# Layer norm written straight to its kept place, a straight-line TensorE loop, and film transposes one step later in a linear-attention block

## The chip, the cores and the metric

One core of a Trainium2 chip runs the whole kernel. The metric is the device time of one execution in microseconds (us), the median of several runs. The engines are named PE (TensorE: matmuls and transposes), DVE (VectorE), ACT (ScalarE), POOL (GpSimd) and SP (SyncE, which here only issues DMAs).

## The reference, cut to what matters

Two batches of 2048 rows with 512 columns, 16 heads of 32 columns:

```
z = layernorm(x)                        # per row
q = softmax over a head's 32 columns of (z*ns + nb) @ Wq + bq
k = softmax over the 2048 rows of (z*ns + nb) @ Wk + bk, masked rows -inf
v = (z*ns + nb) @ Wv + bv, masked rows 0
y = q @ (k^T v), per head
scale, shift = split(silu(emb) @ film_W + film_b)     # "film": one pair per batch
h = layernorm(y) (own scale and bias) * (1 + scale) + shift
out = x + silu(h) @ Wo + bo
```

Everything is float32. Projections are made of three rounded-operand matmuls, high*high + high*low + low*high, so most operands exist as a "high" and a "low" part.

## The kernel before

**Tiling.** Rows go in 16 tiles of 128 per batch. `z32`, `k32` and `eq` keep a whole batch (128 x 16 x 512) in on-chip memory, and slots of them that are free at a given time are lent to other things: `z32` 4 and 5 hold the normalized y (`yn`) and the film rows, 6 and 7 the silu output (`s32`), 8 and 9 the residual (`xb`), 14 and 15 the output tiles (`ob`), 10 to 13 the transposed Gram matrix (`gT`).

**Stages, per batch.** Stage 1 takes x tile by tile: SP loads it to one of two slots of `xs` (L230), DVE takes mean and variance (L711, L713), POOL the inverse root (L355, L357), DVE normalizes in place (L718), PE transposes the result (L1109 by way of L1118), ACT writes its high part (L500), DVE its low part (L724), and PE projects k and q. DVE adds the bias to k and q and keeps the running maximum of k in `colbuf` (L730, L740, L747); q's softmax goes DVE maximum (L750), POOL shift (L362), ACT exponential (L510), DVE sum and reciprocal (L754, L758), POOL scaling (L367), PE transpose, ACT keep (L515). ACT also copies the normalized x from `xs` to `z32` (L505, `z_keep`), since stage 2 needs all of it. Stage 2 is the Gram product of z with exp(k). Stage 3 forms the 512 x 512 attention matrix in blocks (`attn_part`, L1275), scales it (`R32`, named attnT in the profile, L1016 and L1019), multiplies it with q (`attend`, L1326), and takes y through layer norm (L1024, L1026, POOL L426 and L428, L1031), transposes, silu (L673) and the output projection.

**What sets the order.** There is no planner. Each engine has its instruction order written out, and semaphores join them: `wait_ge(s, n)` holds an engine until `s` has counted to `n`. What stands behind a waiting instruction on its engine waits too. In the steady part of stage 1 DVE, ACT, POOL, SP and PE each run a hardware loop of two tiles per round (`Fori`); on PE it is L1205, for tiles 4 to 11.

**Around the edits.** SP's load of tile i (L250 to L253) waits until tile i-2 has been transposed and copied. In batch 0 ACT does at i == 3, behind that step, the rounding of the output weights (`high_parts("o")`, L485), and POOL subtracts in two pairs to get their low parts (L341). In DVE's order, ahead of its loop in batch 0, stand five small instructions that split the embedding (L864 to L870); the first steps of the loop come behind them. Between L1301 and L1314 PE closes the Gram matrix and forms the attention blocks; in batch 0 it transposes the film rows (8 transposes, L1309) between `attn_part(1)` and `attn_part(2)`. DVE turns them into two coefficient tiles in five small instructions (L992 to L1004) before it scales the attention matrix.

```
p1_step on ACT:  zT_high(i+1); exp_q(i-1); eT_keep(i-2); z_keep(i+2)
p1_step on PE:   transpose_z(i+1); project_k(i); transpose_e(i-2); project_q(i)
dve_step:        stats(i+2); zT_low(i+1); normalize(i+2); k_and_sums(i); q_out(i)
```

Of the kernel before, what the change touches and what calls it, by code (L numbers as in the profile page):

```python
# [34 lines left out]
def cond_block(nc, x, emb, mask, ns, nb, wq, bq, wk, bk, wv, bv, wf, bf, fs, fb, wo, bo, out):  # L35
# [13 lines left out]
    with ExitStack() as ctx:  # L49
# [79 lines left out]
        def y_bank(u):  # L129
# [19 lines left out]
        mv_ready, ve_s, rstd_ready, z_ready, z_kept, te_kept = (  # L149
            sem(n) for n in ("mv_ready", "ve_s", "rstd_ready", "z_ready", "z_kept", "te_kept"))  # L150
# [69 lines left out]
        def z_at(b, i, u):  # L220

            return z32[:, i, :] if b and isinstance(i, int) and i < 2 else xs[:, u, :]
# [5 lines left out]
        def _(sp):  # L228
# [232 lines left out]
        def _(act):  # L461
# [32 lines left out]
            for b in range(B):  # L494
# [22 lines left out]
                if b == 0:  # L517
                    zT_high(0, 0)
                    high_parts("k")
                    z_keep(0, 0)  # L520
                    zT_high(1, 1)
                    z_keep(1, 1)
# [3 lines left out]
                    z_keep(2, 0)  # L526
# [6 lines left out]
                    z_keep(3, 1)  # L533
                else:

                    act.wait_ge(yn_ready, n0)
                    z_keep(2, 0)
                    zT_high(2, 0)
                    exp_q(0, 0)
                    z_keep(3, 1)  # L540

                def p1_step(i, u):
# [108 lines left out]
                def next_zT(i):  # L651
# [3 lines left out]
                    for half, signal in enumerate((z_kept, zTh_ready)):  # L655
                        cols = slice(half * C // 2, (half + 1) * C // 2)
                        a.activation(zT_h[:, i, cols, :],
                                     PS[:, 4 + i, half * D // 2:(half + 1) * D // 2].rearrange("p (c t) -> p c t", t=P),
                                     ACT.Copy).then_inc(signal, 1)
# [36 lines left out]
        def _(dve):  # L696
# [6 lines left out]
            def stats(b, i, u):  # L703
# [7 lines left out]
                v.bn_stats(bst[:, slot, :], z_at(b, i, u))  # L711
# [71 lines left out]
            for b in range(B):  # L783
# [58 lines left out]
                if b == 0:  # L842
# [27 lines left out]
                    v.tensor_copy(emb_hl[:, :, 3, :], emb_wide[:, :, 0, :]).then_inc(emb_s1, 1)  # L870
                with dve.Fori(2 if b == 0 else 1, TILES // 2 - 2) as pair:
# [115 lines left out]
                if b == 0:  # L987


                    dve.wait_ge(filmT, 1)  # L990
                    fT = PS[:, 5, 0:2 * C * 2 * B].rearrange("p (c k b) -> p c k b", k=2, b=B)
                    v.tensor_tensor(filmT_s[:, :, :], fT[:, :, 0, :],  # L992
                                    bf_c.unsqueeze(2).broadcast_to([P, 2 * C, B]), ALU.add).then_inc(film_out, 1)
                    dve.wait_ge(film_out, 1)
# [413 lines left out]
```

## Time and profile before

| | us |
|---|---|
| median of 3 runs | 482.76 (482.69 to 482.9) |
| the profiled execution, its own time | 482.92 |
| its span, first to last instruction | 481.2 |
| PE busy | 456.6 (95% of the span) |
| DVE, POOL, ACT busy | 342.0, 276.8, 233.6 |

The busy time of an engine is the sum of its recorded instructions, overlaps counted once. The gap between PE's busy time and the span is where PE stood still. What lies between the span and the execution's own time (1.7 us) is start and end outside the recorded instructions. A row of the timeline gives start and duration in us, engine, line, operation, output<-inputs, and in brackets how long the engine had stood idle and who released it.

### The profile page before, as it was taken

To read this page: it belongs to the slowest core of one execution; us is meant where nothing else is said; L and a number is where in the kernel's file an instruction comes from. 1 tells how busy PE (TensorE), PEld (TensorE's weight loads), DVE (VectorE), ACT (ScalarE), POOL (GpSimd) and SP (SyncE) were. 2 spreads that over 40 slices of the span, in tenths; PEclk is the share of its full clock that TensorE was granted. 3 is DMA by queue.
4 is the path that set the end of the run, shared out by engine and by line. 5 is a ranking of instruction groups with operands and counts; after the bars stand their busy time and mean duration, and the time that the engine had idled before them with its cause. 6 is when DMAs were issued, how large, how long until landed. Compare 5 with 4: busy or idle time off the path is not lost. (4 is left out here: it accounts for less than half of the span.)

```text
span 481.2 us, 7587 instructions
## 1 busy us (share of the span) xinstructions
PE 456.6 (95%) x2334; PEld 373.5 (78%) x2334; DVE 342.0 (71%) x604; ACT 233.6 (49%) x455; POOL 276.8 (58%) x320
## 2 busy tenths in 40 slices
PE   4988999999999997999999999999999999899996
PEld 2766788878777776888888878888788888788884
DVE  5779988886799845655665888888778762665553
ACT  5874333333677734555542333333265651745552
POOL 2466544441799611977783344444368980588772
PEclk9998999999999999999999999999999999999999
DMA  8801011100222410343441121111100000043333
GB/s 245 282 24 44 22 44 44 44 23 0 89 88 66 154 45 0 110 132 132 132 139 59 44 65 29 36 44 46 44 1 1 0 1 1 22 148 124 126 129 110
DMA packets 19398, 34.76 MB, mean 72 GB/s; under 512 B 2572, under 2 KB 2600, under 8 KB 19368
## 3 DMA queue, kind: packets, MB, share of 16 engines
q1 hardware_dynamic: 19352, 34.38, 22.2%
q8 instruction: 16, 0.26, 0.2%
q14 instruction: 14, 0.11, 0.1%
q10 hardware_dynamic: 16, 0.00, 0.0%
HBM read 25.99 MB, written 8.39 MB: 71 GB/s over the span
## 5 line engine op out<-in xcount | busy, mean ns | idle before, releaser
L673 ACT ACTIVATE z<-PS,filmB,filmA 128x128 f32<-128x128 f32 x128 | 48.9, 458 | 49.8 <-PE PS L1109 49.8
L367 POOL TENSOR_TENSOR exp_q<-exp_q,rq 128x512 f32<-128x512 f32 x26 | 27.3, 1051 | 65.9 <-DVE rq L758 65.9
L406 POOL TENSOR_TENSOR z_low<-z,z_high 128x512 fp32r<-128x512 f32 x32 | 45.7, 1432 | 27.5 <-ACT z_high L589 27.5
L1103 PE MATMUL PS<-Wo_high,ek_high 128*128 128x512 f32 x128 | 53.4, 417 | 1.6 <-DVE ek_low L1048 0.9
L510 ACT ACTIVATE exp_q<-eq 128x512 f32<-128x512 f32 (+1 forms) x32 | 20.2, 633 | 70.0 <-PE PS L1109 49.0
L1103 PE MATMUL PS<-Wk_high,zT_high 128*128 128x512 f32 x120 | 50.8, 423 | 0.1
L1103 PE MATMUL PS<-ek_high,z_high 128*128 128x512 f32 x128 | 50.8, 397 | 0.0
L1105 PE MATMUL PS<-Wo_high,ek_low 128*128 128x512 f32 x128 | 50.4, 393 | 0.0
L1040 DVE TENSOR_TENSOR z<-PS,z 128x512 f32<-128x512 f32 x32 | 22.1, 691 | 39.4 <-PE PS L1105 39.0
L1104 PE MATMUL PS<-Wo_low,ek_high 128*128 128x512 f32 x128 | 50.0, 391 | 0.0
L1105 PE MATMUL PS<-ek_high,z_low 128*128 128x512 f32 x128 | 50.0, 390 | 0.0
L1104 PE MATMUL PS<-ek_low,z_high 128*128 128x512 f32 x128 | 49.9, 390 | 0.0
L1103 PE MATMUL PS<-Wq_high,zT_high 128*128 128x512 f32 x120 | 49.8, 415 | 0.0
L1104 PE MATMUL PS<-Wk_low,zT_high 128*128 128x512 f32 x120 | 48.2, 402 | 0.0
L1105 PE MATMUL PS<-Wk_high,zT_low 128*128 128x512 f32 x120 | 48.2, 401 | 0.0
L1105 PE MATMUL PS<-Wq_high,zT_low 128*128 128x512 f32 x120 | 47.2, 393 | 0.0
L1104 PE MATMUL PS<-Wq_low,zT_high 128*128 128x512 f32 x120 | 46.8, 390 | 0.0
L434 POOL TENSOR_TENSOR ek_low<-z,ek_high 128x512 fp32r<-128x512 f32 x28 | 36.1, 1290 | 18.4 <-ACT ek_high L687 18.4
L442 POOL TENSOR_TENSOR z<-xs,bo_rows 128x512 f32<-128x512 f32 x32 | 41.2, 1289 | 2.3 <-DMA xs<-in_x 2.2
L412 POOL TENSOR_TENSOR k<-k,k_max_rows 128x512 f32<-128x512 f32 x28 | 40.1, 1436 | 0.0
L362 POOL TENSOR_TENSOR eq<-eq,q_max 128x512 f32<-128x512 f32 (+1 forms) x26 | 27.6, 1060 | 17.8 <-DVE q_max L750 17.8
L1326 PE MATMUL PS<-attnT,eq 128*128 128x128 f32 x256 | 34.2, 276 | 2.2 <-DVE attnT L1019 2.1
(152 smaller groups left out, 1084.9 us busy)
## 6 DMA issues: line engine op xcount, KB each, us to landing
xs<-in_x SPq DMA_DIRECT2D x62, 256.0 KB, 2.7
out<-z SPq DMA_DIRECT2D x32, 256.0 KB, 2.1
z<-in_L_cond_film_emb_W SPq DMA_DIRECT2D x16, 256.0 KB, 2.7
k<-in_L_cond_Wk SPq DMA_DIRECT2D x4, 256.0 KB, 5.6
k<-in_L_cond_Wq SPq DMA_DIRECT2D x4, 256.0 KB, 6.8
eq<-in_L_cond_Wv SPq DMA_DIRECT2D x1, 1024.0 KB, 7.4
eq<-in_L_cond_film_out_W SPq DMA_DIRECT2D x1, 1024.0 KB, 7.8
z<-in_x SPq DMA_DIRECT2D x2, 256.0 KB, 2.9
```

The lines of the kernel that those rows point to most:

```text
L362: g.tensor_tensor(heads(eq[:, i, :]), heads(eq[:, i, :]), per_head(qm[:, u, :]), ALU.subtract).then_inc(qsub_s, 1)
L367: g.tensor_tensor(heads(es[:, :]), heads(es[:, :]), per_head(rq[:, u, :]), ALU.mult).then_inc(en_ready, 1)
L406: g.tensor_tensor(z_l[:, i % RING, :], z32[:, i, :], z_h[:, i % RING, :].bitcast(F32), ALU.subtract).then_inc(zl_ready, 1)
L412: g.tensor_tensor(k32[:, i, :], k32[:, i, :], M_sb[:, :], ALU.subtract).then_inc(ks_ready, 1)
L434: g.tensor_tensor(ek_l[:, u, :], s32[:, u, :], ek_h[:, u, :].bitcast(F32), ALU.subtract).then_inc(sl_ready, 1)
L442: g.tensor_tensor(xb[:, u, :], xs[:, u, :], bo_b[:, :], ALU.add).then_inc(xb_ready, 1)
L673: a.activation(s32[:, u, cols], PS[:, T_BANK[u], cols], ACT.Silu, bias=filmB[:, c, b:b + 1], scale=filmA[:, c, b:b + 1]).then_inc(silu_rea ...
L1040: v.tensor_tensor(ob[:, u, :], PS[:, 5 + 2 * u, :], xb[:, u, :], ALU.add).then_inc(o_ready, 1)
L1103: nc.tensor.matmul(out_ps, lh, rh, start=start, stop=False)
L1104: nc.tensor.matmul(out_ps, lh, rl, start=False, stop=False)
L1105: return nc.tensor.matmul(out_ps, ll, rh, start=False, stop=stop)
L1326: last = nc.tensor.matmul(y_bank(u)[:, j, :], eq[:, i, j * P:(j + 1) * P], R32[:, j, :], start=True, stop=True)
```

## The change

It has three parts. (1) DVE's normalization reads `xs` and writes `z32[:, i, :]`, PE transposes from there, and ACT's copy `z_keep` is gone with its semaphore; SP's loads wait on the normalization alone; waits that protected lent slots of `z32` in batch 1 move from ACT to DVE, in front of DVE's loop; the first two transposed tiles of the next batch are kept by one ACT instruction each instead of two half-width ones. (2) PE's loop over tiles 4 to 11 is written out. (3) The film transposes move from before `attn_part(2)` to between `attend(0)` and `attend(1)`, and DVE's five film instructions from before the scaling of the attention matrix to behind the first statistics of y.

```diff
@@ sync
                 def load_p1(i, u):
-                    sp.wait_ge(t_done, n0 + i - 1)
-                    sp.wait_ge(z_kept, n0 + i - 1)
+                    sp.wait_ge(z_ready, n0 + i - 1)
                     load_x(b, i, u)
...
                 for i in range(2):
-                    sp.wait_ge(t_done, n0 + TILES)
-                    sp.wait_ge(z_kept, n0 + TILES)
+                    sp.wait_ge(z_ready, n0 + TILES)
                     load_x(b, i, i)
@@ scalar
-                def z_keep(i, u):
-                    act.wait_ge(z_ready, n0 + i + 1)
-                    a.activation(z32[:, i, :], xs[:, u, :], ACT.Copy).then_inc(z_kept, 1)
...
                 def p1_step(i, u):
...
                     eT_keep(i - 2, u)
-                    z_keep(i + 2, u)
                 for i in range(2, 6):
-                    if b == 0 and i == 2:
-                        act.wait_ge(nbsum_s, C - 1)
-                        act.wait_ge(cps_done, 1)
-                    if b and i == 2:
-                        act.wait_ge(ts_done, n0)
-                    if b and i == 4:
-                        act.wait_ge(sl_ready, b * (TILES - 1))
-                        act.wait_ge(o_ready, n0)
-                        for slot in range(2):
-                            act.wait_ge(out_st[slot], 8 * n0)
                     p1_step(i, i % 2)
...
-                    for half, signal in enumerate((z_kept, zTh_ready)):
-                        cols = slice(half * C // 2, (half + 1) * C // 2)
-                        a.activation(zT_h[:, i, cols, :], ...).then_inc(signal, 1)
+                    a.activation(zT_h[:, i, :, :], PS[:, 4 + i, :].rearrange("p (c t) -> p c t", c=C),
+                                 ACT.Copy).then_inc(zTh_ready, 1)
@@ vector
             def normalize(b, i, u):
                 slot = 2 + i if first_of_next(b, i) else u
                 dve.wait_ge(rstd_ready, b * TILES + i + 1)
-                v.tensor_scalar(z_at(b, i, u), z_at(b, i, u), mv[:, slot, 0:1], rstd[:, slot:slot + 1],
+                v.tensor_scalar(z32[:, i, :], x_at(b, i, u), mv[:, slot, 0:1], rstd[:, slot:slot + 1],
                                 ALU.subtract, ALU.mult).then_inc(z_ready, 1)
...
+                if b:
+
+                    dve.wait_ge(ts_done, n0)
+                    dve.wait_ge(sl_ready, b * (TILES - 1))
+                    for slot in range(2):
+                        dve.wait_ge(out_st[slot], 8 * n0)
                 with dve.Fori(2 if b == 0 else 1, TILES // 2 - 2) as pair:
...
-                if b == 0:
-                    dve.wait_ge(filmT, 1)
-                    ...
                 (scaling of the attention matrix, L1008 to L1019)
                 y_out(0, 0)
+                if b == 0:
+                    dve.wait_ge(filmT, 1)
+                    ...
                 y_norm(0, 0)
@@ tensor
-                transposes(4 + u, z_at(b, i, u)).then_inc(t_done, 1)
+                transposes(4 + u, z32[:, i, :]).then_inc(t_done, 1)
...
-                with pe.Fori(2, TILES // 2 - 2) as pair:
-                    for u in range(2):
-                        p1_step(pair * 2 + u, u)
+                for i in range(4, TILES - 4):
+                    p1_step(i, i % 2)
...
                 gram_block(j, 3, False, True).then_inc(g_done, 1)
-                if b == 0:
-                    for c in range(2 * C):
-                        last = nc.tensor.transpose(...film...)
-                    last.then_inc(filmT, 1)
                 attn_part(2)
                 attn_part(3)
...
                 attend(0, 0)
+                if b == 0:
+                    for c in range(2 * C):
+                        last = nc.tensor.transpose(...film...)
+                    last.then_inc(filmT, 1)
                 attend(1, 1)
```

`x_at` is the old `z_at` under a new name.

## Rows read from the trace of the kernel before

**Rows 1.** The page: busy us, share of the span and instructions of each engine.

```profile
PE 456.6 (95%) x2334; PEld 373.5 (78%) x2334; DVE 342.0 (71%) x604; ACT 233.6 (49%) x455; POOL 276.8 (58%) x320
```

**Rows 2.** The waits of PE: who for whom, us in total, times, longest us.

```profile
PE PS L1109 <- DVE xs L718: 7.9, 7, 2.1
PE PS L1109 <- DVE z L1031: 3.1, 2, 1.6
```

**Rows 3.** PE by windows: length, busy (instructions), granted clock, DMA share, GB/s.

```profile
62.40:68.80 6.40, 6.40 (x34) 1.00 0.14 41
268.70:275.10 6.40, 6.40 (x33) 1.00 0.13 41
```

**Rows 4.** The timeline of batch 0, 42 to 53 us, all engines.

```profile
42.25 0.54 DVE L718 TENSOR_SCALAR xs<-xs,mean_var,rstd 128x512 f32<-128x512 f32 x1
42.83 0.63 ACT L505 ACTIVATE z<-xs 128x512 f32<-128x512 f32 x1 [0.77 <-DVE xs L718]
...
43.37 2.18 ACT L485 ACTIVATE Wo_high<-eq 128x512 fp32r<-128x512 f32 x4
...
43.95 0.69 DVE L740 TENSOR_TENSOR colbuf<-colbuf,k 128x512 f32<-128x512 f32 x1
44.06 2.97 POOL L341 TENSOR_TENSOR Wo_low<-eq,Wo_high 128x512 fp32r<-128x512 f32 x2 [3.08 <-ACT Wo_high L485]
...
46.07 0.99 DVE L865 CAST emb_high_low<-emb_g 128x16 fp32r<-128x16 f32 x1
...
46.99 1.04 POOL L367 TENSOR_TENSOR exp_q<-exp_q,rq 128x512 f32<-128x512 f32 x1
...
47.10 0.97 DVE L867 TENSOR_TENSOR emb_high_low<-emb_g,emb_high_low 128x16 fp32r<-128x16 f32 x1
...
47.99 1.08 DVE L869 CAST emb_high_low<-emb_g 128x16 fp32r<-128x16 f32 x1
48.00 1.04 POOL L362 TENSOR_TENSOR eq<-eq,q_max 128x512 f32<-128x512 f32 x1
48.16 0.65 PE L1109 MATMUL PS<-ident,exp_q 128*128 128x128 f32 x4 [0.32 <-POOL exp_q L367]
...
48.99 0.16 DVE L870 CAST emb_high_low<-emb_zero 128x16 fp32r<-128x16 f32 x1
...
50.94 1.48 DVE L718 TENSOR_SCALAR xs<-xs,mean_var,rstd 128x512 f32<-128x512 f32 x1 [0.36 <-POOL rstd L357]
...
52.48 0.66 PE L1109 MATMUL PS<-ident,xs 128*128 128x128 f32 x4 [0.92 <-DVE xs L718]
```

**Rows 5.** The timeline of batch 0, end of stage 2 and start of stage 3.

```profile
180.36 0.40 PE L1105 MATMUL PS<-ek_high,z_low 128*128 128x512 f32 x1
180.69 0.57 PEld L1309 LDWEIGHTS PS<-ident,z 4*128 4x128 f32 x8 [0.36 <-issue]
...
183.36 0.42 DVE L1016 TENSOR_TENSOR attnT<-PS,k_max_rows 128x256 f32<-128x256 f32 x1 [1.12 <-PE PS L1275]
...
187.22 0.55 POOL L428 TENSOR_TENSOR rstd<-mean_var,half_pow 128x1 f32<-128x1 f32 x1
187.79 1.28 ACT L673 ACT_TABLE_LOAD   x1
...
189.36 0.46 ACT L673 ACTIVATE z<-PS,filmB,filmA 128x128 f32<-128x128 f32 x1 [0.29 <-PE PS L1109]
...
190.64 0.47 PE L1103 MATMUL PS<-Wo_high,ek_high 128*128 128x512 f32 x1 [0.42 <-DVE ek_low L1048]
```

**Rows 6.** The same place in batch 1, where there is no film work.

```profile
404.27 0.39 PE L1105 MATMUL PS<-ek_high,z_low 128*128 128x512 f32 x1
...
406.55 0.43 DVE L1016 TENSOR_TENSOR attnT<-PS,k_max_rows 128x256 f32<-128x256 f32 x1 [2.73 <-PE PS L1275]
```

**Rows 7.** DVE by lines (busy us, mean ns | idle before), and SP's last stores of batch 0.

```profile
L1031 DVE TENSOR_SCALAR z<-PS,mean_var,rstd 128x512 f32<-128x512 f32 x32 | 25.9, 810 | 7.8 <-POOL rstd L428 6.3
...
255.08 6.28 SPq L296 DMA_DIRECT2D out<-z  x2
```

More of the change, by code:

```diff
@@ L148, in cond_block @@
             sem(n) for n in ("mneg_s", "emb_ready", "film_row", "filmT", "film_ready"))
-        mv_ready, ve_s, rstd_ready, z_ready, z_kept, te_kept = (
-            sem(n) for n in ("mv_ready", "ve_s", "rstd_ready", "z_ready", "z_kept", "te_kept"))
+        mv_ready, ve_s, rstd_ready, z_ready, te_kept = (
+            sem(n) for n in ("mv_ready", "ve_s", "rstd_ready", "z_ready", "te_kept"))
         t_done, zTh_ready, zTl_ready = sem("t_done"), sem("zTh_ready"), sem("zTl_ready")
@@ L218, in x_arrived, with x_at @@
             eng.wait_ge(x_in[u], 16 * (b * LOADS + p4 * TILES // 2 + 1) + 8 * (i - u))
-        def z_at(b, i, u):
+        def x_at(b, i, u):
             return z32[:, i, :] if b and isinstance(i, int) and i < 2 else xs[:, u, :]
@@ L653, in next_zT @@
                     act.wait_ge(t_done, n0 + TILES + i + 1)
-                    for half, signal in enumerate((z_kept, zTh_ready)):
-                        cols = slice(half * C // 2, (half + 1) * C // 2)
-                        a.activation(zT_h[:, i, cols, :],
-                                     PS[:, 4 + i, half * D // 2:(half + 1) * D // 2].rearrange("p (c t) -> p c t", t=P),
-                                     ACT.Copy).then_inc(signal, 1)
+                    a.activation(zT_h[:, i, :, :], PS[:, 4 + i, :].rearrange("p (c t) -> p c t", c=C),
+                                 ACT.Copy).then_inc(zTh_ready, 1)
                 def silu(i, u):
@@ L710, in stats @@
                     x_arrived(dve, b, i, u, False)
-                v.bn_stats(bst[:, slot, :], z_at(b, i, u))
+                v.bn_stats(bst[:, slot, :], x_at(b, i, u))
                 dve.drain()
@@ L1051, in _ @@
                 y_out(0, 0)
+                if b == 0:
+                    dve.wait_ge(filmT, 1)
+                    fT = PS[:, 5, 0:2 * C * 2 * B].rearrange("p (c k b) -> p c k b", k=2, b=B)
+                    v.tensor_tensor(filmT_s[:, :, :], fT[:, :, 0, :],
+                                    bf_c.unsqueeze(2).broadcast_to([P, 2 * C, B]), ALU.add).then_inc(film_out, 1)
+                    dve.wait_ge(film_out, 1)
+                    v.tensor_tensor(filmT_s[:, :, :], filmT_s[:, :, :], fT[:, :, 1, :], ALU.add).then_inc(film_out, 1)
+                    dve.wait_ge(film_out, 2)
+                    v.scalar_tensor_tensor(out=filmA[:, :, :], in0=filmT_s[:, 0:C, :], scalar=1.0,
+                                           in1=fs_c.unsqueeze(2).broadcast_to([P, C, B]), op0=ALU.add,
+                                           op1=ALU.mult).then_inc(film_ready, 1)
+                    v.scalar_tensor_tensor(out=filmB[:, :, :], in0=filmT_s[:, 0:C, :], scalar=1.0,
+                                           in1=fb_c.unsqueeze(2).broadcast_to([P, C, B]), op0=ALU.add,
+                                           op1=ALU.mult).then_inc(film_out, 1)
+                    dve.wait_ge(film_out, 3)
+                    v.tensor_tensor(filmB[:, :, :], filmB[:, :, :], filmT_s[:, C:2 * C, :],
+                                    ALU.add).then_inc(film_ready, 1)
                 y_norm(0, 0)
@@ L1306, in _ @@
                 gram_block(j, 3, False, True).then_inc(g_done, 1)
-                if b == 0:
-                    for c in range(2 * C):
-                        last = nc.tensor.transpose(PS[:, 5, c * 2 * B:(c + 1) * 2 * B],
-                                                   film[:, c // C, (c % C) * P:(c % C + 1) * P],
-                                                   ident[0:2 * B, 0:2 * B])
-                    last.then_inc(filmT, 1)
                 attn_part(2)
@@ L1354, in _ @@
                 attend(0, 0)
+                if b == 0:
+                    for c in range(2 * C):
+                        last = nc.tensor.transpose(PS[:, 5, c * 2 * B:(c + 1) * 2 * B],
+                                                   film[:, c // C, (c % C) * P:(c % C + 1) * P],
+                                                   ident[0:2 * B, 0:2 * B])
+                    last.then_inc(filmT, 1)
                 attend(1, 1)
```

21 lines of the change are left out of this document (removed).

## The prediction

> **What bounds the kernel now.** I read the page first: PE is busy for 456.6 of 481.2 us [rows 1], so at most 24.6 us can be won by taking waits away, and an edit to another engine is worth something only where PE stands still for that engine. Next the waits of PE: the largest entry is its wait for the normalization, 7.9 us in 7 places; in stage 3 it waits twice for the first normalized y [rows 2]. Then the windows: in the steady part of stage 1 PE is busy for 6.40 of 6.40 us per tile, in batch 0 inside its loop as in batch 1 in the steps that are written out already [rows 3]. So in 16 looped steps nothing can be won, and the change must be judged at the places where PE waits. I went through these on the timeline, asking of each who released the releaser. Two places have something of this change in their chain: the last of these waits in batch 0 ahead of the loop's steady part [rows 4], and the film work [rows 5]. The other six waits for the normalization hang on DVE's own order and on POOL's inverse root, with no copy by ACT and no load in between.
>
> **Part 1, the copies.** Thirty ACT copies of 0.63 us go (16 in batch 0, 14 in batch 1). In the steady part they cost nothing: ACT is 49% busy [rows 1]. They matter once, in batch 0 behind tile 3. There ACT is free at 42.06, waits 0.77 us for the normalization of tile 5 to end, copies it, and only then, at 43.37, starts to round the output weights; POOL starts to subtract 0.69 later, at 44.06 [rows 4]. Without the copy rounding starts at 42.06, 1.31 us earlier, and POOL's first subtraction at about 42.75, as that normalization ends (42.25 + 0.54). What does the shift do? POOL's order behind it is: subtraction, subtraction, scaling of q (46.99), shift of q (48.00). DVE has meanwhile reached its five small embedding instructions. The last takes 0.16 us, but three of them last 0.99, 0.97 and 1.08 us, and each ends as POOL's current instruction ends (47.03, 48.03, 49.04) [rows 4]: in this trace such a DVE instruction waits until POOL's is done. So POOL's order sets when DVE gets to the statistics of tile 6, and with it the normalization at 50.94, for which PE waits 0.92 us until 52.48. With POOL ahead by about 1.25 us its two subtractions end near 45.8, scaling near 46.85 and shift near 47.85, since DVE has given the sum and the maximum that these need ahead of its small instructions, by 46.07. DVE's first small instruction starts at 46.07 as before and ends near 46.85, the second near 47.9, the third now finds POOL idle and takes some 0.16: DVE is through near 48.15 instead of 49.1. That is 0.95 us earlier, and so are the normalization (which meets the second pair of subtractions again and keeps its 1.48 us) and the transposes: 51.53 instead of 52.48. Is PE free then? It was idle from 52.48 - 0.92 = 51.56, and it loses another 0.32 us wait at 48.16 for the scaling of q, so it is free at 51.24. The term is **-0.95 us**. From there PE runs without a wait [rows 3] and DVE falls in step with it, so the gain is kept.
>
> The upper end of this term is all of both waits, 0.92 + 0.32 = 1.24. The lower end comes from the one DVE instruction that now falls into POOL's subtraction and did not before: the running maximum at 43.95 started 0.11 us ahead of POOL and took its 0.69 [rows 4]. With POOL at work since 42.8 it may be held. POOL's first subtraction should end near 44.1, which makes it end near 44.65, as now. Were it held as long as the normalization at 50.94 (1.48 instead of 0.54, so 0.94 more), DVE would lose that and the term would be about 0. I take the full term, because the first subtraction ends so shortly after 43.95. The GPSIMD Engine Reference of the Trainium skill, section Specifications, says that GpSimd's SBUF interfaces are shared with VectorE and that contention comes with VectorE instructions in a two-port mode or with two SBUF inputs. By that rule the running maximum, with two SBUF inputs, is indeed held; the trace agrees for the two-input instruction at 47.10, and it has no running maximum under a POOL instruction.
>
> **Part 1, the rest.** The normalization writes another tile of the same memory than it reads. I cost that at nothing: 0.54 us in place, when POOL is quiet [rows 4]. The nearest row for a worse case is the normalization of y, which reads PSUM: 810 ns [rows 7]; a gain is excluded, as the same 512 elements are read and written. SP's loads come earlier by a transpose and a copy; no DVE statistics waits for a load after the start, and during the start all of SP's transfers go through one queue in their order, so the weights are not overtaken. The four waits put in front of DVE's loop in batch 1 ask for stores of which the last was issued by 255.08 + 6.28 = 261.36 us, while DVE gets there at 268.7 [rows 3, 7] (that window begins there). I cost them at nothing. If a store were late, all of DVE's steps would stand behind it, and PE for the next normalized tile. The loads of the next stage's x leave earlier, past nothing but their own queue. Joining two half-width ACT copies saves 0.06 us beside PE's work.
>
> **Part 2, the loop.** PE's step takes 6.40 us in the loop and 6.40 us written out [rows 3]: at nothing. Twelve step bodies of 64 recorded instructions are added (6 per batch). What would expose them is a pause in supply. The nearest row is the 0.36 us that PE's weight load stood idle for "issue" ahead of the film transposes [rows 5]; once per body that would be 12 x 0.36 = 4.3 us, the upper end.
>
> **Part 3, film.** From the last matmul of the Gram matrix to DVE's first scaling it is 183.36 - 180.36 = 3.00 us in batch 0 and 406.55 - 404.27 = 2.28 us in batch 1, which has no film work [rows 5, 6]. So 0.72 us leave that path. The 8 transposes (0.57) come back behind `attend(0)`, before `attend(1)` and the last transposes of q, while PE would otherwise wait for the first normalized y (3.1 us in the two batches [rows 2]). What is late next is ACT: it must keep those last transposes of q and load a table (187.79, 1.28 us) before silu starts at 189.36 [rows 5]. These come 0.72 - 0.57 = 0.15 us earlier, so the table is in at 188.92; the normalized y, 0.72 earlier, would allow 188.64. Silu starts near 188.95, 0.4 us earlier, and with it the low part for which PE waits at 190.64. The term is **-0.4 us**. DVE's five film instructions stand between the statistics of y and its normalization, beside POOL's inverse root (0.55 at 187.22): 5 x 0.16 = 0.8 us by the small instruction at 48.99 [rows 4]. POOL's root and the handovers around it cover most of that. Uncovered, it would make the normalization 0.8 later, of which 188.95 - 188.64 = 0.3 is free: 0.5 lost. Ends: -0.1 (a small loss) and 0.72.
>
> **The sum.** 0.95 + 0.4 = 1.35 us, rounded to 1.3. The profiled execution took 482.92 with a span of 481.2; the median is 482.76, 0.16 lower, and the terms are differences, so I take them off the median: 482.76 - 1.3 = 481.46, said as **481.5 us**, 0.27% faster. About 0.2% (0.97 us) is what a measurement of this kernel can tell from no change: 481.8 is that line.
>
> **The rivals.**
> - **The held maximum.** DVE's running maximum is held by POOL's second subtraction as well, and the first gain shrinks to 0.1; film keeps 0.4. Time 482.3. For it: the 1.48 us normalization. Against it: the normalization at 50.94 met the second pair of subtractions and was through in 1.48 us, while a pair takes 2.97 [rows 4]. Chance 0.20. This is how the skill's rule on shared interfaces would act at its worst.
> - **Nothing on the path.** POOL's head start is lost and film's five instructions lie bare and take back what it won. Time 482.7. For it: PE is 95% busy and ACT 49%. Chance 0.16.
> - **More than the sum.** Film gives its full 0.72 and the first place both waits, 1.24: 482.76 - 1.96 = 480.8, likelier 481.1. Chance 0.06.
> - **Slower: the normalization to another tile.** At DVE, L718, 0.81 instead of 0.54 us. Each of PE's 7 waits for it and one more for the first tile of batch 1 grow by 0.27: 2.2 us, less 1.3: 483.7. It decides from 1.3 / 8 = 0.16 us per instruction. Against it: both tiles lie in the same memory. Chance 0.04.
> - **Slower: supply of PE's straight code.** 4.3 - 1.3 = 3.0 more: 485.8; it decides from 0.11 us per body. Against it: the written-out step in batch 1 with PE busy all along. Chance 0.04. Advanced Engine Details and Errata of the Trainium skill, section ISA Cache, gives lines of 256 instructions, so an estimate from that page is 3 lines more for 768 instructions, 3 x 0.36 = 1.1 us, which would bring 482.5.
>
> **How the numbers follow.** Forecast 0.50, its own range 481.1 to 481.8. Faster by over 0.2%: forecast and "more", 0.56. Within 0.2%: held maximum, nothing on the path, 0.36. Slower: the two last, 0.08. The range 481.0 to 482.8 takes in the first three cases and leaves out both slower ones and part of "more".
>
> **What would show it.** In the trace after: the ACT rounding of the output weights at 42.06 and POOL's subtraction at 42.7; the third embedding instruction short; PE's wait near 51.5 down to 0.3; stage 3 of batch 0 with 2.28 us between the last Gram matmul and the scaling, silu 8.6 us behind that matmul instead of 189.36 - 180.36 = 9.0; 6.40 us per step of PE; the normalization at 0.54 us when quiet. The forecast is wrong if the maximum (L740) grows to over 1 us, if L718 grows, or if PE shows pauses for "issue" in stage 1.

## The result and the profile after

The changed kernel takes 481.34 us (median of 15 runs, 480.55 to 482.83), the kernel before beside it 482.90 (15 runs, 482.51 to 483.61). The ratio is 0.9968 with a 95% interval of 0.9959 to 0.9976, which is 1.6 us (1.2 to 2.0) less. The profiled execution took 480.91 with a span of 479.0, against 482.92 and 481.2 before: 2.0 and 2.2 us less.

The page's line of busy times, after:

```profile
PE 456.3 (95%) x2334; PEld 373.8 (78%) x2334; DVE 340.0 (71%) x604; ACT 216.6 (45%) x423; POOL 277.0 (58%) x320
```

Two of PE's waits before that [rows 2] does not show (who for whom, us in total, times, longest):

```profile
PE PS L1103 <- DVE ek_low L1048: 0.9, 2, 0.5
PE PS L1103 <- DVE ek_low L1072: 0.7, 2, 0.4
```

and five of its waits after:

```profile
PE PS L1088 <- DVE z L692: 5.6, 7, 2.1
PE PS L1088 <- issue: 2.1, 1, 2.1
PE PS L1088 <- DVE z L991: 2.4, 2, 1.6
PE PS L1082 <- DVE ek_low L1008: 1.4, 2, 0.9
PE PS L1082 <- DVE ek_low L1051: 0.2, 1, 0.2
```

The first line must not be read as 5.6 us for the 7.9 of [rows 2]. The wait of 2.1 us put down to "issue" is the one ahead of tile 5, at 42.86, 0.10 us behind the end of that tile's normalization (42.22 + 0.54); in the trace before the same wait (2.01 us, at 42.85) is among the 7.9. (All ten traces of kernels with the loop written out name it so, with PE 0.10 us behind that end; in the four with the loop it is 0.05 to 0.06. So written-out code may cost 0.04 us here, once.) With the 0.3 us that the list before has for the normalization of the next batch's first tile, the waits for a normalization went from 8.2 to 7.7 us.

PE's work is unchanged [rows 1]; what went is waiting. ACT lost 17.0 us of work, and that shows nowhere in the time by itself. PE's steady step takes 6.40 us as before [rows 3], in both batches (windows after: length, busy time of PE, weight load, DVE, ACT and POOL, granted clock, DMA share, GB/s):

```profile
62.40:68.80 6.40, 6.40 (x34) 5.28 (x33) 5.41 (x11) 1.84 (x5) 2.84 (x5) 1.00 0.12 41
268.70:275.10 6.40, 6.40 (x34) 5.28 (x33) 4.91 (x9) 1.72 (x3) 1.98 (x4) 1.00 0.13 41
```

To see where the 2.2 us went, I lined up the two orders of PE, instruction by instruction, and followed the difference of their start times, "after" less "before". Up to 42 us it is -0.04. It changes for good at three places and by no more than 0.1 us elsewhere: at 51 us to -1.17, at 189 us to -1.41, at 473 us to -2.15.

**Place 1, tile 6 of batch 0.** Timeline after, the instructions that answer to [rows 4]:

```profile
42.22 0.54 DVE L692 TENSOR_SCALAR z<-xs,mean_var,rstd 128x512 f32<-128x512 f32 x1
...
42.61 3.14 POOL L339 TENSOR_TENSOR Wo_low<-eq,Wo_high 128x512 fp32r<-128x512 f32 x2 [1.65 <-ACT Wo_high L483]
...
43.86 1.89 POOL L339 TENSOR_TENSOR Wo_low<-eq,Wo_high 128x512 fp32r<-128x512 f32 x1
...
43.92 0.69 DVE L714 TENSOR_TENSOR colbuf<-colbuf,k 128x512 f32<-128x512 f32 x1
...
46.04 0.75 DVE L839 CAST emb_high_low<-emb_g 128x16 fp32r<-128x16 f32 x1
...
46.83 0.97 DVE L841 TENSOR_TENSOR emb_high_low<-emb_g,emb_high_low 128x16 fp32r<-128x16 f32 x1
...
47.72 0.16 DVE L843 CAST emb_high_low<-emb_g 128x16 fp32r<-128x16 f32 x1
...
49.87 1.38 DVE L692 TENSOR_SCALAR z<-xs,mean_var,rstd 128x512 f32 x1 [0.48 <-POOL rstd L355]
...
51.31 0.66 PE L1088 MATMUL PS<-ident,z 128*128 128x128 f32 x4 [0.31 <-DVE z L692]
```

ACT starts to round at 41.92, POOL to subtract at 42.61 instead of 44.06, and the third small embedding instruction takes 0.16 us instead of 1.08. (The line at 43.86 is the second of POOL's two subtractions, shown by itself.) The statistics, the normalization and the transposes follow 1.07 to 1.19 us earlier, and PE's wait falls from 0.92 to 0.31.

**Place 2, film.** Timeline after, to be read beside [rows 5]; the last matmul of the Gram matrix starts at 179.19:

```profile
181.46 0.42 DVE L976 TENSOR_TENSOR attnT<-PS,k_max_rows 128x256 f32<-128x256 f32 x1 [2.73 <-PE PS L1253]
...
183.84 0.65 PE L1329 MATMUL PS<-ident,z 4*128 4x4 f32 x8
...
185.41 0.60 PE L1088 MATMUL PS<-ident,exp_q 128*128 128x128 f32 x4
185.91 0.81 DVE L991 TENSOR_SCALAR z<-PS,mean_var,rstd 128x512 f32<-128x512 f32 x1 [0.26 <-POOL rstd L426]
186.05 0.60 ACT L625 ACTIVATE eq<-PS 128x512 f32<-128x512 f32 x1 [5.84 <-PE PS L1088]
186.66 1.28 ACT L647 ACT_TABLE_LOAD   x1
...
187.96 0.46 ACT L647 ACTIVATE z<-PS,filmB,filmA 128x128 f32<-128x128 f32 x1
...
189.23 0.47 PE L1082 MATMUL PS<-Wo_high,ek_high 128*128 128x512 f32 x1 [0.91 <-DVE ek_low L1008]
```

From that matmul to DVE's scaling it is now 2.27 us (3.00 before). Behind it sit the 8 film transposes, the second product, the last transposes of q at 185.41, ACT's copy of these at 186.05 and the table load. Silu starts in the moment that the load ends (186.66 + 1.28 = 187.94), so ACT is what is late last, not the normalized y. Before, silu waited 0.29 us for the transposed y [rows 5]; that wait is what is gone.

**Place 3, the end, which I had not in the forecast.** The last load of x, the last residual sum on POOL and the last low split on DVE, first in the trace before:

```profile
469.75 0.34 SPq L230 DMA_DIRECT2D xs<-in_x  x1
...
473.02 1.30 POOL L442 TENSOR_TENSOR z<-xs,bo_rows 128x512 f32<-128x512 f32 x1 [2.20 <-DMA xs<-in_x]
...
473.49 1.38 DVE L1072 TENSOR_TENSOR ek_low<-z,ek_high 128x512 fp32r<-128x512 f32 x1 [1.51 <-ACT ek_high L687]
```

and in the trace after:

```profile
468.25 0.34 SPq L230 DMA_DIRECT2D xs<-in_x  x1
...
470.72 1.30 POOL L440 TENSOR_TENSOR z<-xs,bo_rows 128x512 f32<-128x512 f32 x1 [1.40 <-DMA xs<-in_x]
...
471.99 0.69 DVE L1051 TENSOR_TENSOR ek_low<-z,ek_high 128x512 fp32r<-128x512 f32 x1 [1.52 <-ACT ek_high L661]
```

Before, POOL starts 3.27 us after the load's issue, as soon as it has landed, its sum falls on DVE's split, and the split takes 1.38 us; PE's last work stands behind it. After, it is 2.47 us, POOL is through at 472.02, and the split takes 0.69. That is 0.7 us at the very end, where nothing that follows can absorb it.

### The profile page after: what moved, and what is told of

It reads as the page before. It is cut to its first block and busy times, and to the rows that moved or that the text cites. A ratio compares the mean times of both kernels' runs of the same rounds, so it can differ in the third digit from the quotient of the medians.

```text
span 479.0 us, 7481 instructions
## 1 busy us (share of the span) xinstructions
PE 456.3 (95%) x2334; PEld 373.8 (78%) x2334; DVE 340.0 (71%) x604; ACT 216.6 (45%) x423; POOL 277.0 (58%) x320
## 5 line engine op out<-in xcount | busy, mean ns | idle before, releaser
L1088 PE MATMUL PS<-ident,z 128*128 128x128 f32 x256 | 39.7, 279 | 10.0 <-DVE z L692 5.6
L1088 PEld LDWEIGHTS PS<-ident,z 128*128 128x128 f32 x256 | 31.3, 142 | 20.1 <-DVE z L692 8.2
```

The source lines that it names most:

```text
L1088: last = nc.tensor.transpose(PS[:, bank, c * P:(c + 1) * P], src[:, c * P:(c + 1) * P], ident[:, :])
```

## The experiments

They ran in three groups, each on one chip with runs of the kernel before among them (medians of these: 483.19, 483.31, 483.40). "Line-up" is the difference of PE's start times against another trace, as above. The ratio weighs all runs of a kernel, so that one far run moves it and not the median (483.21 in spread_and_small_later, 488.66 in before_end_hold). The changed kernel was not among them: its 481.34 stood beside 482.90 for the kernel before, which took 0.3 to 0.5 us more in these groups. So a kernel of this table is compared with the changed kernel by the ratios, against 0.9968 (0.9959 to 0.9976), and not by the medians.

| kernel | median us | ratio to before, 95% |
|---|---|---|
| film_alone | 482.96 | 0.9993, 0.9982 to 1.0004 |
| round_first | 482.34 | 0.9980, 0.9970 to 0.9991 |
| loop_written_out | 482.37 | 0.9981, 0.9972 to 0.9990 |
| copies_and_loop | 481.58 | 0.9964, 0.9953 to 0.9976 |
| before_end_hold | 482.61 | 0.9991, 0.9968 to 1.0014 |
| loop_end_hold | 482.46 | 0.9981, 0.9970 to 0.9992 |
| one_copy_back | 482.30 | 0.9980, 0.9970 to 0.9990 |
| last_residual_later | 481.11 | 0.9959, 0.9946 to 0.9972 |
| pool_after_norm | 481.55 | 0.9959, 0.9943 to 0.9974 |
| small_work_later | 480.26 | 0.9929, 0.9916 to 0.9942 |
| subtractions_spread | 480.32 | 0.9944, 0.9925 to 0.9963 |
| spread_and_small_later | 477.09 | 0.9896, 0.9860 to 0.9932 |

### Which part gives what

**round_first**: the kernel before, with ACT's rounding ahead of the copy of tile 5.

```diff
                     eT_keep(i - 2, u)
+                    if b == 0 and isinstance(i, int) and i == 3:
+                        high_parts("o")
                     z_keep(i + 2, u)
...
-                    if b == 0 and i == 3:
-                        high_parts("o")
```

> The kernel before with one thing changed: on ACT, in batch 0, the rounding of the output weights goes ahead of the copy of tile 5 instead of behind it. All 30 copies stay. Theory (the copies cost only in that place, through POOL's order and DVE's small embedding instructions): rounding starts at 42.0, and PE's transposes of tile 6 come 1.1 to 1.2 us earlier, total 481.7, the same as all of part 1. Rival (the gain comes from ACT being relieved of 30 copies): less than 0.3 us.

Two lines swapped give 0.85 us by the medians, two thirds of what was expected. The trace says where the rest is: tile 6 comes 0.84 us earlier than in the kernel before, 0.22 of which was there at 40 us, so the swap gave 0.62 and not 1.1 to 1.2. DVE's running maximum is held in this trace, 1.75 us instead of 0.69 (see copies_and_loop below). **one_copy_back** is the reverse: the changed kernel with that one copy back in its place.

```diff
                     if b == 0 and i == 3:
+                        act.wait_ge(z_ready, n0 + 6)
+                        a.activation(M_sb[:, :], z32[:, 5, :], ACT.Copy)
                         high_parts("o")
```

> The changed kernel, but ScalarE waits for the normalization of tile 5 in batch 0 and copies the normalized tile (to a tile that nobody reads then) ahead of rounding the output weights, as the kernel before did. Theory (the order on ScalarE alone made the gain at this place): rounding starts near 43.4 us again, GpSimd's first subtraction near 44.1, three small embedding instructions on VectorE last about 1 us again, and the first transpose of tile 6 comes 1.0 to 1.2 us later than in the changed kernel: near 482.45 us, 0.9977 of the kernel before. Rival (the gain came from the place of the transposes' input or from fewer copies altogether): tile 6 stays near 51.3 us and the time at 481.3.

The ratio is 0.9980 where the changed kernel has 0.9968, some 0.6 us, and the two intervals overlap. In its trace rounding starts at 43.74, POOL subtracts at 44.43, three small embedding instructions take 1.00, 0.97 and 1.08 us, and tile 6 comes 1.55 us later than in the changed kernel, of which 0.41 was there before 40 us (the clock rose later): about 1.1. From the start of tile 5's normalization to the statistics of tile 6 it is 6.82 us, to the hundredth as in the kernel before, and 5.66 in the changed kernel. One copy of 30 carries the gain of part 1 in the trace; the rival, by which tile 6 would have stayed near 51.3, falls (it came at 52.86).

**film_alone**: only part 3 of the diff, on the kernel before.

> Part 3 alone on the kernel before. Theory (each part has its own place and they add up): nothing changes up to 180 us; the gap from the last Gram matmul to DVE's first scaling goes from 3.00 to 2.28 us, silu and the first output projection come 0.24 us earlier as in the changed kernel, total 482.9 - 0.25 = 482.65, not to be told from no change. Rival (film is worth its full 0.72 us and the changed kernel hides part of it): the first output projection comes 0.7 us earlier, total 482.2.

The time is 0.3 us less with 0.5 of uncertainty on either side, so the runs alone don't tell it from nothing. The line-up against the trace before moves from +0.79 ahead of film to +0.51 behind it, 0.28; in the changed kernel it was 0.24. Both traces agree that it is below the 0.4 that I had.

**copies_and_loop**: parts 1 and 2 without film.

> Parts 1 and 2 without part 3. Theory: PE's transposes of tile 6 at 51.3 instead of 52.5 us, 1.17 us earlier, kept to the end: 482.9 - 1.2 = 481.7; stage 3 of batch 0 as before, 3.00 us to the scaling. Rival (most of the gain sits elsewhere, in loads that come earlier or at the end of the kernel): more than 1.6 us in total though 1.2 show at 52 us.

Most of the change is here (0.9964), and the 481.58 is close to the 481.7 that was expected, but not for the reason given: the line-up against the kernel before goes from -0.49 to -1.11 at tile 6, 0.62 where 1.17 was expected, and from -1.13 to -1.69 at the very end. Its trace, on the timeline at tile 5, holds the reason of the first:

```profile
42.16 2.52 POOL L339 TENSOR_TENSOR Wo_low<-eq,Wo_high 128x512 fp32r<-128x512 f32 x2 [1.64 <-ACT Wo_high L483]
...
43.41 1.27 POOL L339 TENSOR_TENSOR Wo_low<-eq,Wo_high 128x512 fp32r<-128x512 f32 x1
...
43.47 1.76 DVE L714 TENSOR_TENSOR colbuf<-colbuf,k 128x512 f32<-128x512 f32 x1
...
46.65 0.16 DVE L839 CAST emb_high_low<-emb_g 128x16 fp32r<-128x16 f32 x1
...
46.84 1.03 DVE L841 TENSOR_TENSOR emb_high_low<-emb_g,emb_high_low 128x16 fp32r<-128x16 f32 x1
47.80 0.16 DVE L843 CAST emb_high_low<-emb_g 128x16 fp32r<-128x16 f32 x1
...
47.95 0.68 DVE L685 BATCH_NORM_STATS2 bn_parts<-xs 128x6 f32<-128x512 f32 x1
```

The running maximum is held, 1.76 us instead of 0.69; so it is in round_first (1.75) and last_residual_later (1.75). In return POOL's pair takes 2.52 us where it took 3.14 in the changed kernel, and the first small instruction waits for nothing. That does not make up for it. The statistics of tile 6 start at 47.95 here and at 47.88 in the changed kernel's trace, but this trace was 0.46 us ahead at tile 5. Counted from the start of tile 5's normalization (41.76 here, 42.22 there) it is 6.19 us, in all three traces with a held maximum, against 5.66 in the changed kernel's and 6.82 in the kernel before. DVE is busy without a pause from the maximum to the small instructions, and POOL waits for it twice, 0.79 us ahead of the scaling of q and 0.27 ahead of the shift. So a held maximum takes back 0.53 us of the 1.16 that part 1 gives. Three traces have the changed kernel's orders up to this place (its own, copies_and_loop, last_residual_later), and the maximum is held in two of them.

### Writing out the loop, and the end

**loop_written_out**: only part 2.

```diff
-                with pe.Fori(2, TILES // 2 - 2) as pair:
-                    for u in range(2):
-                        p1_step(pair * 2 + u, u)
+                for i in range(4, TILES - 4):
+                    p1_step(i, i % 2)
```

> Part 2 alone: only PE's loop over tiles 4 to 11 is written out on the kernel before. Theory: nothing, 6.40 us per tile as in the loop, total 482.9 +- 0.3. Rival (the loop costs PE time at its branch, or the straight code waits for its supply): over 0.5 us to either side, seen as a PE step other than 6.40 us.

It missed: 0.8 us less, where I expected nothing. The steps of PE still take 6.40 us. The line-up against the trace before goes from -0.12 at 20 us to -0.34 ahead of the end, and 0.5 more comes at the last split, which takes 0.86 us here. Two more kernels take the end out of the comparison: POOL may start its last residual sum only behind DVE's last split but one.

```diff
-                    for i in range(TILES - 2, TILES):
-                        residual(i, i % 2)
+                    residual(TILES - 2, 0)
+                    pool.wait_ge(sl_ready, B * (TILES - 1))
+                    residual(TILES - 1, 1)
```

**before_end_hold** is the kernel before with this, **loop_end_hold** has part 2 besides.

> The kernel before, but GpSimd starts the last residual sum only after VectorE has given the last 128-wide low split but one of y. This takes away what differed at the end between the kernels. Theory (in some runs of the kernel before, the last residual sum lies on VectorE's last split and costs up to 0.65 us; this depends on when the last load lands): the last split takes 0.69 us, the spread gets narrower, and the median falls by 0.2 to 0.6 us: 482.5 where the kernel before takes 483.0. Rival (the end is no matter of these runs): within 0.15 us of the kernel before.

> The kernel before with its two TensorE loops of stage 1 written out, and with the last residual sum held as in before_end_hold. Theory (writing the loops out gives nothing in the steps, and the 0.8 us that this part alone showed came from the end): the same time as before_end_hold, within 0.2 us. Rival (writing out gives something of its own, as the 0.2 to 0.3 us by which the whole of TensorE's order stood earlier in that run): 0.3 to 0.8 us below before_end_hold.

Medians: the end alone 0.8 less (the ratio's interval is wide, as one of its twelve runs took 488.66), the loop alone 0.8, both together 0.9. The two are 0.15 us apart, within the 0.2 expected. So the loop and the hold win the same thing, and it lies at the end; what is left for the loop by itself is at most the 0.2 to 0.3 of the body, which these runs don't tell from nothing. The last split takes 0.69 us in both traces. Why the written-out loop changes the end is seen one step back: from the issue of the last load to POOL's start it is 3.27, 3.47 and 3.66 us in the three traces with the loop and no hold (the kernel before, round_first, film_alone), and 2.5 to 2.8 in the seven traces without loop and hold.

The DMA view shows what lies beside that load. In the kernel before, from its issue until it has landed:

```profile
q8 instruction: 1, 0.02, 1.9%
xs<-in_x SPq DMA_DIRECT2D x1, 256.0 KB, 3.2
```

and in the changed kernel the same for the load before the last, at 464.2:

```profile
q8 instruction: 1, 0.02, 2.2%
xs<-in_x SPq DMA_DIRECT2D x1, 256.0 KB, 3.7
```

(The queue's line gives packets, MB and share of the 16 engines; the load's line its size and the us from issue to landing.) One packet of 16 KB on the queue named instruction, which takes 0.9 to 1.6 us in these traces, runs beside either load. In the four traces with the loop (one of them with the hold) it starts 0.5 to 1.1 us behind the issue of the last load, and that load lands after 3.2 to 3.7 us. In the ten with the loop written out it starts 0.5 to 1.2 us behind the issue of the load before the last; the last has none beside it and lands after 2.4 to 2.8 us. Over all 14 traces, in the last stage of batch 1, the 19 loads with such a packet 0.2 to 1.3 us behind their issue took 3.2 to 4.3 us, and the other 176 took 2.4 to 2.9, but for four (3.0 to 3.4), each issued 0.7 to 0.8 us behind the start of such a packet. So the written-out loop shifts these packets, and the last load no longer meets one. No run moves that packet alone, so this much is read from the traces and not shown by an edit.

**last_residual_later** puts the hold on the changed kernel.

> The changed kernel, but GpSimd starts the last residual sum only after VectorE has given the last low split but one (128 elements wide) of y. Nothing else is touched. Theory (some 0.65 us at the end is decided by whether that residual sum and VectorE's last split lie on each other): the last split is 0.69 us in every run, the wait of TensorE for it stays at 0.2 us or less, and the spread of the runs gets narrower: median 480.9 to 481.3. Rival (the spread comes from the clock's rise in the start alone): median and spread as in the changed kernel, 481.3 with 1 us and more between the runs.

The split is 0.69, as it was in the changed kernel's trace without it, and the ratio of 0.9959 is 0.4 us from the changed kernel's, inside the intervals. The five runs span 0.95 us, no proof of a narrower spread. The changed kernel had most of that gain already. (In the six other traces without loop and hold the split takes 0.82 to 0.94.)

### What still stands in the way, and a better version

**pool_after_norm**: POOL waits for a normalization before it starts what would lie beside it.

```diff
                     if b == 0 and i == 2:
+                        pool.wait_ge(z_ready, 5)
                         nb_sum(2, "v", range(2, C))
                     if b == 0 and 3 <= i < 5:
+                        pool.wait_ge(z_ready, i + 3)
                         w_low_parts("o", 2 * C, (i - 3) * C // 2)
```

> The changed kernel, but in batch 0 GpSimd starts its subtractions of weights and the sum behind tile 2 only after VectorE has ended the normalization that would otherwise run beside them (three waits, of which two lie ahead of the subtractions). Theory (a normalization is 1.4 to 1.5 us instead of 0.54 only because a GpSimd instruction runs beside it): the normalization of tile 6 takes 0.54 us, TensorE's wait of 0.31 us at 51.3 us goes, and the one ahead of tile 4 gets about 0.8 us shorter: near 480.3 us. Rival (GpSimd's work that is put off holds the next VectorE instructions instead, or its own results are late): the waits move to the small embedding instructions or the scaling of q: 481.3 us or more.

The normalization of tile 6 on its timeline, POOL's next scaling of q and PE's wait for it:

```profile
49.29 0.55 DVE L694 TENSOR_SCALAR z<-xs,mean_var,rstd 128x512 f32 x1 [0.48 <-POOL rstd L355]
...
52.86 1.05 POOL L365 TENSOR_TENSOR exp_q<-exp_q,rq 128x512 f32<-128x512 f32 x1
...
53.97 0.66 PE L1090 MATMUL PS<-ident,exp_q 128*128 128x128 f32 x4 [0.66 <-POOL exp_q L365]
```

The mechanism is right: 0.55 us instead of 1.38, and tile 6 comes 1.42 earlier than in the changed kernel. But the median is 481.55 and the ratio 0.9959, no gain that the intervals tell. The pair that was put off holds POOL until 52.90, so the scaling of q behind it is late and PE waits for it at 53.97; 0.8 of the 1.42 is gone there. (The normalization of tile 7 waits 1.19 us for POOL's root, but PE does not wait for that tile.) Then a window of stage 3 (length, busy time of PE, weight load, DVE, ACT and POOL, granted clock, DMA share, GB/s):

```profile
184.00:186.00 2.00, 2.00 (x11) 2.00 (x12) 1.56 (x8) 0.00 (x0) 0.74 (x2) 0.54 0.03 8
```

In this trace the clock is at its lower level, 1.2 GHz, from 184.2 to 187.6, where the changed kernel's is at 2.4, and 1.0 us more is lost there. The rival was right in kind: the wait moved.

**small_work_later**: DVE's four head masks and five embedding instructions go behind its last step of stage 1.

```diff
-                    dve.wait_ge(head_s, 3)
...
-                    dve.wait_ge(emb_ready, B)
...
                 k_stage(TILES - 1, 1)
+                if b == 0:
+                    dve.wait_ge(head_s, 3)
...
+                    dve.wait_ge(emb_ready, B)
...
```

> The changed kernel, but VectorE does its head masks of the convolution values and the five small embedding instructions not in the first tiles of batch 0, but behind its last k stage of stage 1. Theory (these small instructions delay normalizations for which TensorE waits): the normalization of tile 5 comes about 0.9 us earlier, the wait of 2.05 us at 42.9 us shrinks by as much, that of 0.31 at 51.3 goes, and the fall of the clock at 44 us may go with it; behind stage 1 they cost under 0.3 us: near 480.3 us. Rival (at the new place they are in the chain of the Gram matrix and the scaling, or GpSimd's work holds other instructions in their stead): 481.3 us or up to 482.5.

480.26, near the 480.3 expected; the ratio, 0.9929 against 0.9968, puts it 1.9 us below the changed kernel, with intervals apart. In its trace PE's wait ahead of tile 5 falls from 2.05 to 1.27 us and the one ahead of tile 6 goes, while a new one of 1.23 us for the scaling of q stands between them. **subtractions_spread** leaves these where they are and gives POOL one subtraction in each of four steps instead of two pairs.

```diff
-                    if b == 0 and 3 <= i < 5:
-                        w_low_parts("o", 2 * C, (i - 3) * C // 2)
+                    if b == 0 and i >= 4:
+                        pool.wait_ge(z_ready, i + 3)
+                        w_low_parts("o", 2 * C, i - 4)
```

(with one subtraction per call of `w_low_parts`)

> The changed kernel, but GpSimd's four subtractions for the low part of the output weights no longer stand in two pairs in its steps 3 and 4 of batch 0, but one each in its steps 4 to 7, each behind the normalization of that step. Theory (these pairs are what delays VectorE and the scaling of q at 44 to 52 us, whatever stands behind them): the normalization of tile 6 takes 0.54 us, the third small embedding instruction waits for nothing, TensorE's waits near 48 and 51 us go, and the following tiles show no new wait: near 480.2 us, 1.1 less than the changed kernel. Rival (a wait of the same size stands behind them, as VectorE's own order of small instructions in these tiles): within 0.4 us of the changed kernel.

480.32, by the ratio (0.9944) 1.2 us below the changed kernel, the intervals just overlapping. The normalization of tile 6 takes 0.55, the running maximum 0.68, and of the small ones only the two-input one is still long, beside POOL's shift of q. PE's wait ahead of tile 6 did not go (0.47), since now everything before it is earlier too.

**spread_and_small_later** has all of these, with the sum behind tile 2 held and the end hold.

> The changed kernel with four things together: the subtractions spread over steps 4 to 7, the sum behind tile 2 held until the normalization of tile 4 has ended, VectorE's head masks and small embedding instructions behind stage 1, and the last residual sum held. Theory (each takes away another wait of TensorE in batch 0 and at the end): 479.3 us, 0.992 of the kernel before. Rival (they remove the same wait, and what is left hangs on VectorE's own chain): as small_work_later alone, 480.3 us, 0.993.

It beats both kernels: 477.09, 2.2 us below the theory's figure, so both figures missed; the ratio is 0.9896, which is 3.5 us from the changed kernel's. The profiled execution took 479.24, and two windows of its trace say why it was above the median (columns as above):

```profile
42.00:44.00 2.00, 2.00 (x7) 1.72 (x7) 2.00 (x5) 2.00 (x5) 0.17 (x1) 0.50 0.42 125
44.00:46.00 2.00, 2.00 (x8) 1.62 (x7) 1.83 (x5) 0.19 (x1) 1.73 (x2) 0.74 0.02 6
```

The clock is at the lower level from 42 to about 45. Four of the seven runs have a mean granted clock of 1.000 and took 476.83 to 477.09; the two at 0.996 beside the outlier (483.21) took 478.92 and 479.24. So a fall of the clock costs this kernel about 2 us (the outlier, also at 0.996, is not explained). In the kernel before the same fall lies at 44 to 47 us, under the chain through DVE and POOL, and costs nothing: film_alone, which has the same order there, had no fall, was 0.70 us behind the kernel before ahead of that place and 0.70 behind it, and waited 1.90 us for the scaling of q instead of 0.32.

## Why the prediction was right, and where it was off

Forecast 481.5, measured 481.34. The sign and the two places held, and the chain of part 1 is there link by link. That the number is within 0.2 us is in part luck: the largest missing term, 0.7 us at the end, was not in the sum, part 3 came out smaller, and the held maximum, which the forecast set aside, takes 0.5 us back in some executions. The profiled execution, which had the end and no held maximum, took 480.91, below the forecast's own range of 481.1 to 481.8. Term by term:

- **Part 1, place 1: right in mechanism, 1.13 for 0.95.** The line-up goes from -0.04 to -1.17. Every link (rounding, subtraction, third instruction, statistics, normalization, PE's wait of 0.3) is in the trace after within 0.3 us of the forecast time. The 0.2 more are small terms: the statistics started 0.27 us ahead of where DVE was forecast to be through (47.88 for 48.15) and the normalization took 1.38 for 1.48, while the wait for the root ahead of it grew from 0.36 to 0.48.
- **The held maximum: it occurs, and its price is 0.53 us, not 0.85.** The maximum took 1.76, 1.75 and 1.75 us in three traces (and 1.32 in small_work_later), over the 1 us that the forecast named as a sign of being wrong, and part 1 then gives 0.63 instead of 1.16. The rival had it leave 0.1. The forecast took the full term because the first subtraction ends so near to the maximum's start; what holds the maximum is the second, recorded 0.06 us ahead of it. In the trace after it is recorded 0.06 us ahead as well (43.86 and 43.92), and there POOL was the one held. So which of the two waits is not told by these starts, and the full 1.13 in the trace after is one of two outcomes. The medians, 0.85 us for round_first and 0.6 by the ratios for one_copy_back, lie about in that range.
- **Normalization to another tile, four waits in front of the loop: nothing, as costed.** 0.54 us when quiet, and no new wait in batch 1.
- **Part 2: right for the steps, wrong for the kernel.** 6.40 us per step, no new pauses, the supply rival fell. (The forecast named pauses for "issue" in stage 1 as a sign; the one that the list after has, 2.1 us, is but for 0.04 the old wait for tile 5.) But I looked for its effect in stage 1 alone, and it acts on the last load: 0.65 to 0.8 us at the end, the largest term that was missing. The step that failed is "at nothing" for part 2; the trace before had the 1.38 us split in plain view on PE's last wait.
- **Part 3: right in mechanism, 0.24 for 0.4.** The 2.28 came out as 2.27 and ACT is what was late next. The step that was mis-sized is the return of the transposes: I took 0.57 us, their time where they stood. DVE's scaling starts 1.90 us earlier than before, the last transposes of q (185.41 for 186.54) 1.13 earlier: the film transposes cost 0.77 there, all of what had been won, so nothing reached ACT. The table load ends 8.75 us behind the Gram matmul (8.56 forecast), silu starts at 8.77. DVE's five instructions cost nothing, as said.

1.13 + 0.24 + 0.7 = 2.1 us is what the two profiled executions differ by (2.0). With a held maximum the sum is 1.5, and the medians differ by 1.6; how often the maximum is held in the changed kernel's runs is not known. On the medians of the single parts part 1 (0.85), part 2 (0.8) and film (0.2, not told from nothing) add up to 1.9.

## What to carry to other kernels

When work is taken from an engine that is half idle, ask what stands next in that engine's order at the few places where the bottleneck waits: here one copy of thirty mattered, because rounding weights stood behind it. Price a held instruction as a bundle with its holder, since the one gets back part of what the other loses, and measure the bundle from a start that both traces share: by absolute times this one seemed to cost nothing, and it costs 0.53 us. And read the last two microseconds of a trace as closely as the first wait, as nothing behind them can absorb a delay and a change far away can move them: here, instruction packets that meet another load.

## What was unexpected of the hardware

- **VectorE and GpSimd hold each other, and either can be the one that waits.** Beside a 512-wide GpSimd instruction the normalization took 1.36 to 1.49 us instead of 0.54, a 16-wide cast 0.75 to 1.09 instead of 0.16, the two-input maximum 1.76 instead of 0.69, while single-input reductions and operations that read PSUM kept their 0.68 and 0.63. Where the maximum was not held, GpSimd's pair took 3.14 instead of 2.52. The Trainium skill, SBUF — State Buffer, section SBUF: two separate sides, says that of a VectorE instruction in a two-port mode or with two SBUF inputs and a GpSimd instruction the one that starts first has the shared pair of ports for its whole length. The trace agrees that the loser waits until the other instruction ends, and does not slow down evenly: the held casts end within 0.1 us of GpSimd's instruction. Who was first can't be read off: GpSimd's second subtraction is recorded 0.06 us ahead of the maximum both where the maximum was held (copies_and_loop, 43.41 and 43.47) and where the subtraction was (the trace after, 43.86 and 43.92).
- **A load beside a 16 KB packet of the instruction queue lands about 0.9 us later**: 3.2 to 4.3 us in 19 cases, against 2.4 to 2.9 in 172 of the 176 without one 0.2 to 1.3 us behind the issue.
- **The rise of the clock in the start came anywhere from 11.9 to 15.2 us** in fourteen traces of kernels that are nearly alike until then. It goes from 1.2 to 2.4 GHz there, and PE's order is up to 1.6 us apart behind it (round_first to small_work_later). Where the order of the engines is the same this stays: film_alone and before_end_hold are 0.70 and 0.63 us behind the kernel before at 20 us and as much at 53 us. So single traces differ by that much for no reason of their code.
- **A fall of the clock for 3.4 us costs 0 or 2 us, depending on the cover.** It begins between 41.6 and 43.9 us in eight of the fourteen traces and at 184.2 in one. Of the eight traces in which the clock rose by 13.5 us, seven have it at 42.6 to 43.9 and one at 184.2; of the six in which it rose at 14.0 or later, five have none and one has it at 41.6. In all fourteen PE has stood still for 1.3 to 2.1 us shortly before, until somewhere between 41.8 and 43.5 us (2.01 us until 42.85 in the kernel before). What decides it was not settled.
